# Unread products ahead of the first image, unloads between the weights' roundings, and the last rows in two parts

### What does this kernel compute?

```python
def conv(x, squeeze_w, squeeze_b, expand1x1_w, expand1x1_b, expand3x3_w, expand3x3_b):
    s = relu(einsum('oc,nchw->nohw', squeeze_w, x) + squeeze_b)
    e1 = relu(einsum('oc,nchw->nohw', expand1x1_w, s) + expand1x1_b)
    e3 = relu(conv3x3(s, expand3x3_w, padding=1) + expand3x3_b)
    return concatenate([e1, e3], axis=1)

def gn(v, G=32, eps=1e-5):                # mean and variance over 16 channels and all pixels
    return (v - mean) / sqrt(var + eps)

out = x + conv(gn(x), ...)
```

### What does the change do?

TensorE makes products of image 0 into `odd_banks`, which nothing reads, at three places ahead of image 0's convolutions. ScalarE unloads the first two squeeze quarters of image 0 between the roundings of the weights. GpSimd's first split waits for VectorE's first `p_low`. In the last image the last difference is kept ahead of a store, and the last odd rows go in two halves, with the final addition on VectorE and a store for each half.

```diff
+        def last_rows(h):
+            return of_parity(stage[(N * SUBS - 1) % STAGES][:, :, :], 1)[:, h]
...
+                stores = (N * SUBS - t + STAGES - 1) // STAGES + ((N * SUBS - 1) % STAGES == t)
+                sp.wait_ge(stage_stored[t], 16 * stores)
...
@@ TensorE
+            def keep_busy(count):
+                for n in range(count):
+                    for h in range(HALVES):
+                        pe.matmul(odd_banks[h * S:(h + 1) * S, 0, 0:QC], images[0][:, 0, h, 0:S],
+                                  images[0][:, 0, h, 0:QC], start=True, stop=True)
+
+            pe.wait_ge(landed[0][0][0], 16)
+            pe.wait_ge(landed[0][BANDS - 1][KC - 1], 16)
+            keep_busy(2)
             pe.wait_ge(consts_landed, 5 * 16)
             group_means(0)
             group_spread(0)
+            keep_busy(1)
             bias_shift(0)
             for n in range(QUARTERS):
                 squeeze(0, 0, n)
+            keep_busy(5)
             pe.wait_ge(weights_ready, 1 + PLANES)
             images_run(period)
@@ ScalarE, last image
+                if not has_next:
+                    keep_diff(i, 3)
                 store1(i, b, 1, 1)
                 store3(i, 2)
...
-                keep_diff(i, 3)
+                    keep_diff(i, 3)
...
                 relu3(i, 3, 0)
                 if not has_next:
-                    relu3(i, 3, 1)
-                    store3(i, 3)
+                    for h in range(HALVES):
+                        act.wait_ge(last_added, h + 1)
+                        act.activation(last_rows(h), last_rows(h), ACT.Relu,
+                                       bias=e_bias[:, KC - 1:KC]).then_inc(last_relu, 1)
+                    act.wait_ge(e3_out, 2 * N * SUBS - 1)
+                    for h in range(HALVES):
+                        act.wait_ge(last_out, h + 1)
+                        act.dma_start(out_v[i, :, KC - 1, h, (BANDS - 1) * BC:BANDS * BC],
+                                      stage[(N * SUBS - 1) % STAGES][:, h, :]).then_inc(
+                                          stage_stored[(N * SUBS - 1) % STAGES], 16)
@@ ScalarE, weights
                 if n == SUM:
+                    act.wait_ge(borders_zeroed, 1)
+                    unload_squeeze(0, 0)
                     act.wait_ge(weights_summed, 2)
                 if n == DIFF:
+                    unload_squeeze(0, 1)
                     act.wait_ge(weights_summed, 3)
                 act.activation(w3_high[:, n, :], src, ACT.Identity, scale=factor).then_inc(weights_high, 1)
-            act.wait_ge(borders_zeroed, 1)
-            for n in range(QUARTERS):
+            for n in range(2, QUARTERS):
                 unload_squeeze(0, n)
@@ GpSimd
                 finish3(i, 3, 0)
-                if not has_next:
-                    finish3(i, 3, 1)
...
+            pool.wait_ge(p_low_done, 1)
             s_split_low(0, 0)
@@ VectorE, last image
                 if not has_next:
-                    add_odd(i, 3)
+                    dve.wait_ge(odd_done, N * SUBS)
+                    for h in range(HALVES):
+                        dve.tensor_tensor(last_rows(h), pixels(odd_banks)[:, h], diff[:, h, :, :],
+                                          ALU.subtract).then_inc(last_added, 1)
+                    for h in range(HALVES):
+                        dve.wait_ge(last_relu, h + 1)
+                        dve.tensor_tensor(last_rows(h), last_rows(h),
+                                          of_parity(x_block(b, BANDS - 1, KC - 1), 1)[:, h], ALU.add).then_inc(last_out, 1)
```

More of the change, by code:

```diff
@@ L177, in fire_kernel @@
         e3_out = sem("e3_out")
+        last_added = sem("last_added")
+        last_relu = sem("last_relu")
+        last_out = sem("last_out")
         def wait(eng, semaphore, count):
@@ L244, in _ @@
             for t in range(STAGES):
-                sp.wait_ge(stage_stored[t], 16 * ((N * SUBS - t + STAGES - 1) // STAGES))
+                stores = (N * SUBS - t + STAGES - 1) // STAGES + ((N * SUBS - 1) % STAGES == t)
+                sp.wait_ge(stage_stored[t], 16 * stores)
         @block.tensor
```

### Where does the old version spend its time?

How to read it: one execution, slowest core, us unless ns; L and a number is a source line. 1 busy time by engine, 2 the same in 40 slices (tenths; PEclk the granted TensorE clock), 3 DMA queues, 4 the chain that set the end, 5 groups by cost and what they waited for, 6 DMA issues and landing times.

```text
span 1532.0 us, 35466 instructions
## 1 busy us (share of the span) xinstructions
PE 1486.4 (97%) x14592; PEld 1248.9 (82%) x14592; DVE 1219.3 (80%) x2277; ACT 816.7 (53%) x1062; POOL 1126.8 (74%) x589
## 2 busy tenths in 40 slices
PE   3799999999999999999999999999999999999997
PEld 1788889888889888889888889888898888898886
DVE  7887887887887877888878788878888878888852
ACT  1455555555555555555555555555555555555554
POOL 3467787777787777887777887777877777877777
PEclk9899999999999999999999999999999999999999
DMA  9387877778877788877788877788777788777734
GB/s 312 124 288 284 316 271 256 269 279 295 306 269 262 263 290 296 292 265 269 267 290 305 282 263 277 263 284 317 270 264 276 265 284 327 257 270 271 276 142 177
DMA packets 140592, 414.85 MB, mean 271 GB/s; under 512 B 8592, under 2 KB 8976, under 8 KB 140432
## 3 DMA queue, kind: packets, MB, share of 16 engines
q1 hardware_dynamic: 70800, 207.05, 40.6%
q10 hardware_dynamic: 69632, 205.54, 35.0%
HBM read 207.03 MB, written 205.52 MB: 269 GB/s over the span
## 4 chain that ended last, share of the span: by engine, by line
PE 94%; DVE 2%; POOL 2%; DMA 1%; ACT 1%; issue 0%; SPq 0%; POOLq 0%; ACTq 0%; DVEq 0%
PE odd L290 27%; PE squeeze L256 22%; PE even L290 20%; PE shared L290 14%; PE shared L311 6%; PE even L311 2%; PE squeeze L274 1%; PE odd L311 1%; DVE pieces L609 1%; POOL stage L558 1%; DMA image<-x_dram 1%; PE squeeze L264 1%; PE squeeze L268 1%; POOL image L550 1%; SPq L202 0%
## 5 line engine op out<-in xcount | busy, mean ns | idle before, releaser
L558 POOL TENSOR_TENSOR stage<-stage,image 128x784 f32<-128x784 f32 x256 | 508.1, 1985 | 292.2 <-ACT stage L452 292.2
L550 POOL TENSOR_TENSOR image<-e_kept,image 128x784 f32<-128x784 f32 x256 | 500.5, 1968 | 7.2 <-ACT e_kept L444 7.2
L609 DVE BATCH_NORM_STATS2 pieces<-image 128x6 f32<-128x392 f32 x1024 | 495.3, 552 | 10.0 <-DMA image<-x_dram 9.7
L452 ACT ACTIVATE stage<-stage,e_bias 128x784 f32<-128x784 f32 x256 | 243.0, 950 | 218.2 <-DVE stage L704 139.1
L256 PE MATMUL squeeze<-image,wsq 128*64 128x392 f32 x2048 | 346.1, 496 | 1.0 <-ACT rows L418 1.0
L256 PEld LDWEIGHTS squeeze<-image,wsq 128*64 128x64 f32 x2048 | 145.2, 138 | 181.0 <-issue 179.3
L290 PE MATMUL odd<-p_high,w_high 64*128 64x398 f32 x1536 | 267.2, 344 | 0.0
L290 PE MATMUL odd<-p_low,w_high 64*128 64x398 f32 x1536 | 265.2, 341 | 0.0
L290 PE MATMUL odd<-p_high,w_low 64*128 64x398 f32 x1536 | 264.9, 341 | 0.0
L444 ACT ACTIVATE e_kept<-shared,e_bias 128x784 f32<-128x784 f32 x160 | 146.5, 916 | 191.4 <-PE shared L311 165.0
L290 PE MATMUL even<-p_high,w_low 64*128 64x398 f32 x1152 | 199.4, 342 | 0.0
(11 more groups left out here) (76 smaller groups left out, 2080.3 us busy)
## 6 DMA issues: line engine op xcount, KB each, us to landing
image<-x_dram SPq DMA_DIRECT2D x256, 784.0 KB, 7.5
out_dram<-image ACTq DMA_DIRECT2D x128, 784.0 KB, 5.5
out_dram<-stage ACTq DMA_DIRECT2D x128, 784.0 KB, 5.0
image<-expand_w_dram SPq DMA_DIRECT2D x2, 576.0 KB, 12.3
wsq_raw<-squeeze_w_dram SPq DMA_DIRECT2D x1, 128.0 KB, 13.1
image<-expand_w_dram SPq DMA_DIRECT2D x2, 64.0 KB, 12.7
averager<-group_mean_dram SPq DMA_DIRECT2D x1, 64.0 KB, 10.2
sq_bias_raw<-squeeze_b_dram SPq DMA_DIRECT2D x2, 0.2 KB, 10.2
```

Source lines behind the costliest of these rows:

```text
L452: act.activation(rows_of, rows_of, ACT.Relu, bias=e_bias[:, chunk:chunk + 1]).then_inc(e3_relu, 1)
L550: pool.tensor_tensor(res, e1_kept[j % 2][:, :, :], res, ALU.add).then_inc(e1_out, 1)
L558: pool.tensor_tensor(rows_of, rows_of, x_rows, ALU.add).then_inc(e3_out, 1)
L609: dve.bn_stats(pieces[:, k, 2 * q + h, :], images[b][:, k, h, q * QC:(q + 1) * QC]).then_inc(pieces_done, 1)
```

### What were the times without the change?

| what | value |
|---|---|
| median of 3 runs | 1534.6 us (1534.21 to 1535.23) |
| the profiled execution: time, span | 1533.86 us, 1532.0 us |
| busy: TensorE, VectorE, ScalarE, GpSimd | 97%, 80%, 53%, 74% |
| TensorE's share of the chain that ended last | 94% |
| TensorE busy, 20 to 30, 30 to 40, 40 to 50 us | 4.59, 9.00, 4.73 us |
| TensorE busy, 60 to 70 us | 8.02 us |
| TensorE busy, 1510 to 1520, 1520 to 1532 us | 8.34, 2.60 us |
| granted clock, 27 to 32, 47 to 52.5, 64 to 68 us | 1.00, 0.50, 0.70 |

### What was expected?

TensorE, 97% busy, was taken to set the pace, so gains lay only at the ends where it waits: 3.4 us at the start and 2.8 us at the end, 6.2 us together, giving 1528.4 us, range 1525.6 to 1531.4.

### Faster or slower?

New time over old: 0.9965, so close to no change.

The changed kernel takes 1529.35 us in the median of 7 runs (1528.6 to 1531.76), the kernel before 1535.15 us (7 runs, 1533.55 to 1535.82). The ratio is 0.9965, 95% interval 0.9953 to 0.9977: faster by 5.4 us, 3.5 to 7.2. The profiled executions differ by nearly as much: 1528.82 us with a span of 1527.0 us, against 1533.86 and 1532.0 us. Two things make up these 5.0 us: TensorE's last product ends 1.5 us earlier, and the span ends 3.5 us sooner after it.

A forecast was written before the change was run, and what follows sets the result against it.

The forecast's parts named there:

- 3.4 us at the start: Start of the kernel: rows of image 0 ready 3.4 us earlier, 2.4 us from the clock and 1.0 us from the wait.
- 2.8 us at the end: After the last products (end 1522.6 us): half-size operations on VectorE, last store out near 1525.0 us, 2.8 us earlier.
- the unread products bring TensorE to the upper clock by 27.4 us: Start, first two squeeze quarters: 7.87 us against 5.49 us for the next two; at the upper clock about 2.4 us go.
- the third quarter no longer waits for ScalarE: Start, third squeeze quarter: its wait from 35.3 to 36.31 us goes with unloads between the weight roundings, 1.0 us.
- moving GpSimd's split is worth nothing in sum: Start: GpSimd's later start frees one VectorE subtraction (2.61 us) of overlap, which falls on the next ones; worth nothing.
- an earlier start of the convolutions at the upper clock is worth nothing: Image 0's convolutions: TensorE only waits longer for VectorE's addition of the even rows at 60.02 us; worth nothing by itself.
- restarts at the lower clock as before: TensorE's restart at 61.05 us, after VectorE's even addition: claimed to run at the lower clock, as before the change.

### Why was the prediction right in its sum and wrong on the clock?

The forecast was 1528.4 us, 6.2 us less, as 3.4 us at the start and 2.8 us at the end. Measured are 1529.35 us and 5.4 us less (ratio 0.9965, 0.9953 to 0.9977).

The main cause of the measured gain is the end of the kernel, where nothing hides the last rows' way out: from the end of TensorE's last product to the end of the span passed 9.4 us before and 5.9 us after, 3.5 us of the 5.0 us between the two profiled executions. That stretch was 5.9 us in all four profiled kernels with the early difference and the last rows in halves, and 9.4 us in both that have neither. With these edits of the end alone the kernel took 1532.6 us, 2.9 us less than before (1.4 to 4.5); with the edits of the start alone (unread products, unloads, GpSimd's wait) it took 1533.24 us, 2.1 us less (0.8 to 3.5).

- **Step that failed: the unread products bring TensorE to the upper clock by 27.4 us, so that the first two squeeze quarters lose 2.4 us.** In the changed kernel's trace the products did bring the clock up, but TensorE then idled 1.23 us until the squeeze weights were scaled; the granted clock was 0.50 from about 26 to after 32.5 us, and the squeezes again ran first at the lower clock. With the edits of the start alone they hadn't brought it up at all ahead of the squeezes: their second group of four took 1.58 us instead of 0.88 us. Without any of the products the kernel took 1529.98 us (ratio 0.9963, 0.9950 to 0.9975), which the intervals don't tell from the time with them. With six products instead of two in that gap the profiled execution kept the clock up, the squeezes took 10.61 us instead of 13.57 us, and it took 1525.78 us: so the gain of that size exists, but the products as placed don't bring it.
- **Right: the third quarter no longer waits for ScalarE, 1.0 us.** The wait was 1.00 us in the kernel before, 1.88 us in the kernel with the end alone, and none in any kernel that unloads between the roundings. Two kernels without unread products, which differ only in the unloads and in GpSimd's wait, took 1529.98 us with these and 1532.6 us without: the start's gain is there without the products. How the rest of the start divides is only read from two traces: of the 1.42 us by which TensorE goes on earlier, 0.41 us are there when the first averaging product starts (22.31 us against 22.72; this moment lay anywhere from 22.31 to 23.07 us in the eight profiled executions, so they aren't shown to be the change's), 0.36 us come between it and the first squeeze, where the small averaging products took 0.40 us instead of 0.56 at the raised clock, and 0.68 us within the squeezes, from the 1.00 us wait less a longer stretch at the lower clock.
- **Right: moving GpSimd's split is worth nothing in sum.** The overlap moved from one VectorE subtraction (2.61 us where it takes 0.97) to another (2.23 us where it takes 0.57), 1.6 us each time; from the first plane to the even addition VectorE needed 18.45 us before and 18.48 us after. No run moves the split alone. The Trainium skill, page "SBUF — State Buffer", section "Who interferes with whom", says that a VectorE operation with two inputs in SBUF, the on-chip memory, contends with a GpSimd operation that reads it, for ports that only one of them holds at a time; the traces agree: VectorE's two last additions took 2.27 us when a GpSimd addition of 1.84 us was under way, and 1.08 us when it had nearly finished.
- **Right: an earlier start of the convolutions at the upper clock is worth nothing.** TensorE started them at 44.11 us instead of 47.07 and at the upper clock, and idled 5.13 us instead of 1.90 us ahead of its next products, which wait for VectorE's even addition. But that it then "restarts at the lower clock as before" misread the kernel before: there the first six products of the restart took 0.81 us, at the upper clock, and the granted clock was down later (0.51 from 63 to 64 us); after the change they took 1.35 us. From the restart through the next 42 products passed 6.82 us before and 6.17 us after, but 6.14 to 7.10 us over the four profiled kernels with earlier rows. So with the clock's changes behind the restart an execution gained up to 0.7 us or lost up to 0.3 us, and the 1.5 us by which the last product ends earlier are no more exact than that.
- **Mis-sized: the end, 2.8 us forecast, 3.5 us measured.** The forecast counted the time of the last store's issue only, and that was right: the last of the two issues begins 2.4 us after the last product (1523.50 against 1521.09 us) where it began 5.2 us after it before, which is 2.8 us. The other 0.7 us, which the sum left out, are the smaller store: the last one lands 2.9 us after its issue, where one of twice its size took 3.7 us. Neither edit does it alone: with only the difference kept early the stretch was 8.2 us, with only the last rows in halves 7.8 us.

Between the two profiled executions the start brought 1.5 us for the 3.4 forecast, and the end 3.5 us for 2.8. That the sum came within 1 us is in part luck: the miss of the unread products was partly made up by the quicker landing of the small last store.

### What carries over to other kernels?

Where one engine is busy for 97% of the span, look at the stretch behind its last instruction: split the last piece, so that engines overlap and the last store is small, and look in the queues for work that waits in order behind a store it doesn't need. Unread products must reach up to the work that shall profit from them: with 1.23 us of idle time behind them the clock had fallen again here, and whether they pay is told by leaving them out. An earlier start counts only as far as the next engine in the chain starts earlier as well: count the chain from its busiest engine.

### What did the runs show of the hardware?

The moment at which the clock comes up differs between executions of the same TensorE program: 30.7 us in the changed kernel without its unread products and 33.0 us in the kernel before with the end's edits alone, both with their first squeeze near 27.3 us. The 64 squeeze products took 12.37 us in the one and 13.70 us in the other (8.21 and 5.49 us). The Trainium skill, page "TensorE: Matmul & The Clock Gate", section "What's actually happening", says that one kernel can start with different numbers of slow products from run to run; these traces agree, and a single profile therefore doesn't size a clock term here to better than 1 to 2 us.

Ahead of the first change of clock the profile showed a granted clock of 1.00 where the pace says otherwise: before the change, at 1.00 from 27 to 32 us by the profile, a pair of squeeze products came every 0.65 us, and every 0.33 us from 33 us on. Their weight loads (PEld, two for each pair) show it:

```profile
28.12 0.24 PEld L256 LDWEIGHTS squeeze<-image,wsq 128*64 128x64 f32 x2 [0.42 <-issue]
28.77 0.24 PEld L256 LDWEIGHTS squeeze<-image,wsq 128*64 128x64 f32 x2 [0.42 <-issue]
...
33.16 0.14 PEld L256 LDWEIGHTS squeeze<-image,wsq 128*64 128x64 f32 x2 [0.19 <-issue]
33.49 0.14 PEld L256 LDWEIGHTS squeeze<-image,wsq 128*64 128x64 f32 x2 [0.19 <-issue]
```

The pace of equal products is the safer reading at the start of a kernel.
